# A one-core DLRM tower: a new order of the software pipeline's steps, with throttled weight loads

## The diff under test

In step i the expansion of unit i still opens the step, but the Gram matrix and the shuffle are now those of unit i-1: Gram directly after the expansion, shuffle after the contraction. ScalarE's and VectorE's copies for them move along. The flat layer of a tile, its five products, is spread over steps k=0 (two, at the end) and k=1 (three); top2, top1, x_sums and a few setup operations move to other places. The first weight loads wait for one another instead of being queued at once. The four dense products alternate between banks pg and ph instead of taking pg, ph and the two banks of pv, and the expansion of unit 0 no longer waits for them; the Gram matrix of unit 0 does.

```diff
@@ -233,7 +233,7 @@
         def d_bank(o):
-            return (pg[:, :], ph[:, :], pv[:, 0, :], pv[:, 1, :])[o]
+            return (pg[:, :], ph[:, :])[o % 2]
         def z_out():
@@ -268,16 +268,21 @@
             sp.dma_start(w1s[:, KD:KW, :], w1[:, KD:KW, :]).then_inc(ld_wr, 16)
+            sp.wait_ge(ld_wr, 16)
             for q in range(4):
+                if q:
+                    sp.wait_ge(placed, 16 * q)
                 n, lo = (NK, NK) if q < 3 else (NK - 1, NK + 1)
                 at = PR * ((q + 1) % 4)
                 sp.dma_start(wb[PR * q:PR * q + PR, 0:n, :], wlt[at:at + PR, lo:lo + n, :]).then_inc(placed, 16)
             sp.dma_start(wb[3 * PR:P, NK - 1, :], wlt[3 * PR:P, NG - 1, :]).then_inc(placed, 16)
+            sp.wait_ge(placed, 16 * 5)
             for q in range(4):
+                if q:
+                    sp.wait_ge(merged, 16 * q)
                 lo = 0 if q < 3 else 1
                 at = PR * ((q + 1) % 4)
                 sp.dma_start(mw[PR * q:PR * q + PR, 0:NK, :], wlt[at:at + PR, lo:lo + NK, :]).then_inc(merged, 16)
-            sp.wait_ge(placed, 16 * 5)
             for r in range(NM - 1):
                 at = PR * ((r + 1) % 4) + NM
                 sp.dma_start(wb[r:P:PR, 0:NK, :], wlt[at:at + NM, (r + 1) // 4, :].rearrange("(g q) d -> q g d", q=4)
@@ -369,7 +374,6 @@
                 if u == 0:
                     pe.wait_ge(setup_v, V["ws9r"])
-                    pe.wait_ge(dense_ready, KH)
                 else:
                     pe.wait_ge(t_ready, 2 * u)
                 for s in range(2):
@@ -392,7 +396,10 @@
                     pe.wait_ge(setup_a, AS["xt"])
                     pe.wait_ge(setup_a, AS["ones"])
                 if u:
-                    pe.wait_ge(zq_ready, u)
+                    pe.wait_ge(z_ready, u)
+                    pe.wait_ge(zx_ready, u)
+                else:
+                    pe.wait_ge(dense_ready, KH)
                 for s in range(2):
                     for j in range(UR):
                         b = t * TILE + s * HALF + UR * m + j
@@ -510,6 +517,8 @@
             def dense_rows(o):
                 if o == 0:
                     pe.wait_ge(ld_wr, 16)
+                if o >= 2:
+                    pe.wait_ge(dense_ready, o - 1)
                 for c in range(KR):
                     mm = pe.matmul(d_bank(o), w1s[:, KD + c, o * P:(o + 1) * P], dts[:, c, :],
                                    start=(c == 0), stop=(c == KR - 1))
@@ -549,56 +558,54 @@
                 if 0 <= i < NU:
                     expand_bias(i)
                     expand(i)
+                if 0 <= i - 1 < NU:
+                    gram(i - 1)
                 if 0 <= i + 1 < NU:
                     contract(i + 1)
-                if 0 <= t and k == 0:
-                    flat_linear(t, 0)
                 if 0 <= t and k == 1:
-                    flat_linear(t, 3)
-                    flat_linear(t, 4)
+                    flat_linear(t, 2)
                 if 0 < t and k == 2:
                     top2(t - 1, 2)
                     top2(t - 1, 3)
                 if 0 <= t and k == 3:
                     top1(t, 0)
-                    top1(t, 1)
                 if i in (2, 3):
                     zx_weights(2 * i - 4)
+                if 0 <= i - 1 < NU:
+                    shuffle(i - 1)
                 if 0 <= i + 2 < NU:
                     transposes(i + 2)
-                if 0 <= t and k == 0:
-                    flat_linear(t, 1)
-                if 0 < t and k == 1:
-                    top2(t - 1, 0)
+                if 0 <= t and k == 1:
+                    flat_linear(t, 3)
                 if 0 <= t and k == 2:
                     z_transposes(t)
                 if 0 <= t and k == 3:
-                    top1(t, 2)
-                if i == -1:
-                    x_sums()
+                    top1(t, 1)
                 if 0 <= i + 2 < NU:
                     quadratic(i + 2)
-                if 0 <= i < NU:
-                    gram(i)
                 if i in (-2, -1):
                     dense_rows(2 * i + 4)
                     dense_rows(2 * i + 5)
                 if 0 <= t and k == 0:
-                    flat_linear(t, 2)
-                if 0 < t and k == 1:
+                    flat_linear(t, 0)
+                    flat_linear(t, 1)
+                if 0 < t and k == 0:
+                    top2(t - 1, 0)
                     top2(t - 1, 1)
+                if 0 <= t and k == 1:
+                    flat_linear(t, 4)
                 if 0 < t and k == 2:
                     top3(t - 1)
                 if 0 <= t and k == 3:
+                    top1(t, 2)
                     top1(t, 3)
+                if i == 1:
+                    x_sums()
                 if i in (2, 3):
                     zx_weights(2 * i - 3)
-                if 0 <= i < NU:
-                    shuffle(i)
+            flat_linear(NT - 1, 2)
             flat_linear(NT - 1, 3)
             flat_linear(NT - 1, 4)
-            top2(NT - 2, 0)
-            top2(NT - 2, 1)
             top2(NT - 2, 2)
             top2(NT - 2, 3)
             top1_dense()
@@ -761,36 +768,36 @@
             x_affine()
             for i in range(-2, NU + 1):
                 t, k = i // UPT - 1, i % UPT
+                if i == 2:
+                    x_sums_copy()
                 if 0 <= i < NU:
                     squares(i, 0)
                     squares(i, 1)
                 if 0 <= t and k == 2:
                     std_o(t)
+                if 0 <= i - 1 < NU:
+                    zq_base(i - 1)
+                if 0 <= i < NU:
+                    std_y(i)
                 if 0 <= i + 1 < NU:
                     wt_copy(i + 1)
-                if 0 <= i < NU:
-                    std_y(i)
-                if i == 0:
-                    x_sums_copy()
                 if 0 <= i + 2 < NU:
                     embt_copy(i + 2)
+                if 0 <= i - 1 < NU:
+                    z_copy(i - 1)
+                    zx_copy(i - 1)
+                if 0 < t and k == 0:
+                    relu1_tile(t - 1)
+                if 0 < t and k == 2:
+                    relu2(t - 1)
+                if 0 <= i + 2 < NU:
+                    std_rows(i + 2)
                 if i == -2:
                     dense_copy(0)
                     dense_copy(1)
                 if i == -1:
                     dense_copy(2)
                     dense_copy(3)
-                if 0 < t and k == 0:
-                    relu1_tile(t - 1)
-                if 0 < t and k == 2:
-                    relu2(t - 1)
-                if 0 <= i < NU:
-                    zq_base(i)
-                if 0 <= i + 2 < NU:
-                    std_rows(i + 2)
-                if 0 <= i < NU:
-                    z_copy(i)
-                    zx_copy(i)
                 if i == 2:
                     scale_merged(0)
                     scale_merged(1)
@@ -798,6 +805,7 @@
                     scale_merged(3)
                 if i == 3:
                     scale_x_rows()
+                if i == 4:
                     zx_weights_copy()
             relu2(NT - 2)
             std_o(NT - 1)
@@ -1056,6 +1064,8 @@
                 if 0 <= i < NU:
                     var_y(i, 0)
                     var_y(i, 1)
+                if 0 <= i - 1 < NU:
+                    zq_merge(i - 1)
                 if 0 <= t and k == 2:
                     normalise(t)
                 if 0 <= i < NU:
@@ -1063,15 +1073,11 @@
                     scale_y(i, 1)
                 if 0 <= i + 2 < NU:
                     products(i + 2)
-                if 0 <= i < NU:
-                    zq_merge(i)
-                if 0 <= i + 2 < NU:
                     scale_rows(i + 2)
                 if i == -2:
                     spread_wsi_rest()
-                if i == -1:
+                if i == 0:
                     merge_mask()
-                if i == 0:
                     z_weights()
                 if i == 1:
                     merged_scales()
```

## The computation

```python
e = jnp.stack([tbl_0[ids[:, 0]], ..., tbl_25[ids[:, 25]]], axis=1)
x = layer_norm(dense_t @ Wd.T, gd, bd)
y = layer_norm(jnp.einsum('bnd,ed->bne', e, Ws), gs, bs)
y = jnp.einsum('bne,pn->bep', y, Wsi)
y = jnp.swapaxes(layer_norm(y, gsi, bsi), 1, 2)
T = jnp.concatenate([x[:, None, :], y], axis=1)
Z = jnp.einsum('bnd,bmd->bnm', T, T)
z = layer_norm(Z[:, TRIL_I, TRIL_J] @ Wl.T, gl, bl) * mask
h = jnp.concatenate([z, dense_t], axis=1)
h = jnp.maximum(h @ W_top1 + b_top1, 0.0)
h = jnp.maximum(h @ W_top2 + b_top2, 0.0)
y = h @ W_top3
```

## The kernel as it stood

| | |
|---|---|
| median of the runs | 197.18 us |
| profiled execution, its own time | 196.67 us |
| its span | 194.9 us |
| PE busy / PEld / DVE / ACT / POOL | 152.3 / 103.6 / 114.9 / 72.1 / 103.1 us |
| share of the ending chain: PE, DVE, ACT, issue, DMA, POOL | 52, 18, 9, 9, 6, 4% |

### Its profile

One profiled execution on the slowest core, in us unless ns is written; L12 is line 12 of the kernel. 1 busy time (PEld: TensorE's weight loads), 2 busy tenths in 40 slices (PEclk: granted clock), 3 DMA queues, 4 the chain that ended last, 5 costly groups with the idle time before them and its releaser, 6 DMA issues.

```text
span 194.9 us, 5295 instructions
## 1 busy us (share of the span) xinstructions
PE 152.3 (78%) x2211; PEld 103.6 (53%) x2211; DVE 114.9 (59%) x268; ACT 72.1 (37%) x185; POOL 103.1 (53%) x112
## 2 busy tenths in 40 slices
PE   0362396985849897989778999998999996959794
PEld 0261253334435564545466866665875665644593
DVE  0838124338789818675688765779868567460500
ACT  2007102244334282725245263364445534311111
POOL 5777777877777777777777777787000000000000
PEclk9999999999699999999999999999999999799969
DMA  5999553434346111111111111111000000000000
GB/s 164 379 210 219 103 123 94 111 110 123 95 130 185 34 29 30 27 27 24 30 30 28 27 28 27 30 32 27 10 3 0 3 3 0 3 2 3 0 0 0
DMA packets 6965, 12.21 MB, mean 63 GB/s; under 512 B 2445, under 2 KB 2701, under 8 KB 6718
## 3 DMA queue, kind: packets, MB, share of 16 engines
q1 hardware_dynamic: 3614, 8.47, 15.7%
q0 software_dynamic: 3328, 3.41, 9.0%
HBM read 11.87 MB, written 0.00 MB: 61 GB/s over the span
## 4 chain that ended last, share of the span: by engine, by line
PE 52%; DVE 18%; ACT 9%; issue 9%; DMA 6%; POOL 4%; SPq 0%; ACTq 0%; POOLq 0%; DVEq 0%
PE pg L400 7%; PE pv L385 6%; PE po L429 5%; PE pq L343 5%; DVE vary L837 5%; DMA emb<-table,idx 4%; PE pw L363 4%; PE pg L415 4%; DVE tt L847 4%; POOL emb L318 3%; PE ph L460 3%; ACT sq L642 3%; PE pv L377 2%; PE po L536 2%; PE ph L472 2%
## 5 line engine op out<-in xcount | busy, mean ns | idle before, releaser
L318 POOL DMA_INDIRECT emb<-table,idx x104 | 100.5, 966 | 31.8 <-issue 31.4
L837 DVE TENSOR_REDUCE vary<-sq 128x16 f32<-128x512 f32 x32 | 20.5, 681 | 19.0 <-ACT sq L642 18.9
L363 PEld LDWEIGHTS pw<-sel,emb 128*128 128x128 f32 x128 | 18.9, 190 | 14.8 <-issue 8.3
L363 PE MATMUL pw<-sel,emb 128*128 128x192 f32 (+4 forms) x128 | 21.9, 314 | 1.9 <-DVE emb L829 1.9
L642 ACT ACTIVATE sq<-pv 128x512 f32<-128x512 f32 x32 | 17.3, 593 | 12.9 <-PE pv L385 12.8
L343 PE MATMUL pq<-g,embt 128*128 128x128 f32 x104 | 16.4, 300 | 7.1 <-ACT embt L625 6.9
L847 DVE TENSOR_TENSOR tt<-pv,invy 128x512 f32<-128x512 f32 x32 | 20.6, 686 | 0.6
L343 PEld LDWEIGHTS pq<-g,embt 128*128 128x128 f32 x104 | 13.7, 202 | 13.2 <-ACT embt L625 11.0
L385 PE MATMUL pv<-wt,wvf 64*128 64x512 f32 x64 | 17.7, 633 | 0.0
L817 DVE TENSOR_TENSOR prod<-pq,emb 128x384 f32<-128x384 f32 (+1 forms) x16 | 9.4, 589 | 13.7 <-PE pq L343 10.5
L654 ACT ACTIVATE zq<-pg 128x144 f32<-128x144 f32 x16 | 4.6, 290 | 34.4 <-PE pg L400 34.4
(11 more groups left out here) (138 smaller groups left out, 211.3 us busy)
## 6 DMA issues: line engine op xcount, KB each, us to landing
wl<-wlt SPq DMA_DIRECT2D x8, 256.0 KB, 2.8
emb<-table,idx POOLq DMA_INDIRECT x104, 2.6
mw<-wlt SPq DMA_DIRECT2D x4, 256.0 KB
wb<-wlt SPq DMA_DIRECT2D x3, 256.0 KB, 8.6
w1s<-w SPq DMA_DIRECT2D x3, 256.0 KB, 2.7
b_sb<-pack_b SPq DMA_DIRECT2D x1, 648.5 KB, 5.0
dts<-denset SPq DMA_DIRECT2D x1, 512.0 KB, 5.4
w1s<-w SPq DMA_DIRECT2D x1, 512.0 KB, 7.5
```

What stands on the lines that cost most here:

```text
L318: pool.indirect_dma_start(emb[:, k, :], None, table, bass.IndirectOffsetOnAxis(ap=idx[:, k:k + 1], axis=0)).then_inc(gathered[u], 16)
L363: mm = pe.matmul(pw[(t * UPT + mm_) % 2][:, (lo - UR * mm_) * PR:(hi - UR * mm_) * PR], lhs, sel[:, c, lo - b0:hi - b0, :].rearrange("p j ...
L837: dve.tensor_reduce(vary[u % 2][:, s * UR:(s + 1) * UR], sq[:, s, :].rearrange("p (b q) -> p b q", q=PR), AX.X, ALU.add).then_inc(vary_rea ...
```

## Expected

TensorE was taken to set the pace from 42 us on; the start's gain was lost to the wait for wl, and 197.2 less 8 us of idle time was given as 189.5 us, between 183.5 and 196.

## Measured

Slower: a run takes 4.4% more time than it did.

The changed kernel takes 205.57 us (median, 204.18 to 207.46) against 196.59 us for the kernel before in the same runs: a ratio of 1.0436, 95% interval 1.0339 to 1.0534. It is slower by 4.4%. Ratios and their intervals leave out runs more than 1.5% above the fastest of their kernel, while medians are of all runs.

A forecast was written before the change was run, and what follows sets the result against it.

The forecast's parts named there:

- The step on the loads: Weight loads at the start: seven new waits at about 2.8 us, less queue time, put wl complete near 63 us.
- the lead from an earlier start: Start: the first unit's last gather lands some 5 us earlier, but this is lost again waiting for wl in step 2.
- steps 2 to 4 come out level: Steps 2 to 4: TensorE stands for wl until about when it did this work before, so no net gain or loss.
- The strongest other way: Step 2: wl lands 10 us later than estimated, the pipeline stands for all of it, 199 us; any slower result had 0.12.
- The gain in the steps: Steps after 88 us: Gram and shuffle a step later, waits covered by other matmuls; 7 to 8 of about 10 us back.
- its busy time is the floor: TensorE from 42 us on: busy for 129.6 of 152.9 us, no matmul removed, so only idle time can be won back.
- the 5 foreseen: Start: the first unit's last gather, which takes 8.6 us to land, should land some 5 us earlier with throttled loads.

## Review

### Why the prediction was wrong

**The main cause.** The weight loads, now made to wait for one another, hold up TensorE: they cost 11.2 of the 16 us between the predicted 189.5 and the measured 205.6 us. (A step here is one turn of the software pipeline; wl are the flat layer's weights.) The folding of the flat layer's weights in step 2 needs all eight loads of wl, and these were complete at 67.6 us instead of 52.4. TensorE reached the folding at 52.8 us and stood for 14.9 us. With only the loads put back as they were, the kernel took 194.4 us instead of 205.6; with only the loads' waits added to the kernel before, its runs took 199.4 to 204.6 us against 193.5 to 198.5 (ratio 1.029, interval 1.010 to 1.047). So the loads cost time in either order of the steps. The other 5.0 us are a copy that the change moved (below): with it put back as well, the kernel took 189.4 us.

**The step on the loads was mis-sized.** The prediction had seen the chain: seven new waits of one load each put wl later, and the folding waits for it. It estimated wl at 63 us, and concluded that the lead from an earlier start would be lost, but that steps 2 to 4 come out level. The waits were worth more than they were given. Seven waits at 2.8 us are 19.6; the seven loads waited for after w1 took 3.0 to 3.6 us each, 22.6 in sum, and w1 in front of them another 6.5, until 10.5 us. wl began 17.5 us later and was complete 15.2 us later, not 11. So the folding began 6.7 us after the time it had before (67.7 against 61.0 us): the lead of 9 us which the pipeline had at step 2 was lost, as foreseen, and step 3 began 8.3 us late on top. The strongest other way was given as 199 us for wl another 10 us later than estimated; less than 5 of those 10 us came, and even with the moved copy put back the kernel took 198.2 us, so that way was under-priced. The Trainium skill, page "DMA: Bandwidth & Descriptors", section "Anatomy of one DMA — SWDGE (gpsimd) path", gives a transfer that GpSimd issues a fixed part of about 2.0 us beside bytes over 436 GB/s; for 256 KB that is an estimate of 2.6 us. The loads here are issued by SyncE, and those of 256 KB that were waited for measured 2.7 to 4.2 us, 2.7 only late in the stretch: the figure is near the lowest of them, and the others were above it.

**The clock was left out.** The prediction put nothing on what a stand does to TensorE's clock. After the stand the granted clock over the next 9 us was 0.68 (the lower level is 1.2 GHz, the upper 2.4), and the four matmuls of the folding took 3.75 us instead of 1.88. The four matmuls behind the late copy also took 3.75 us, at a granted clock of 0.50. That is 1.9 us each time, on top of the wait.

**One move of the change was not priced at all.** The copy of the folded weights went from the end of step 3 to the end of step 4, while the first two flat products still lie in step 4. They now wait 2.84 us for it and run at the lower clock. With the copy moved back alone the kernel took 198.2 us instead of 205.6; by the traces 4.9 us of that are the copy's, and 1.6 are an earlier wl in that execution. With the loads as before, the same move took the kernel from 194.4 to 189.4 us.

**The gain in the steps was mostly not there.** The prediction took 7 to 8 us from the idle time of TensorE after 88 us, on the view that its busy time is the floor. (Its sum, 197.2 less 8, is 189.2 and not 189.5; nothing hangs on that.) With loads and copy put back, 3.9 us came after 88 us: the nine steps 5 to 13 went from 71.2 to 70.8 us, and 3.5 us came from step 14 on. In the changed kernel itself the same two stretches gave 0.3 and 3.4 us. In the nine steps the copies behind the Gram matrix were mostly covered as foreseen (that wait fell from 3.2 to 1.0 us), but other dependent pairs took their place: TensorE's waits for the transposed and the scaled rows of a unit rose from 0.6 to 3.0 us, and the busy time of the same matmuls grew from 65.2 to 66.8 us. The trace does not settle whether those longer busy times are real or come from how the profile sets a matmul's end. The Trainium skill, page "Perfetto Trace Analysis", section "Identifying the Most-Contended Engine", says that matmul busy time is a poor measure of the distance from the engine's limit; the growth of 1.6 us in unchanged work is in keeping with it. At the end of the pipeline it was the clock, which the prediction had not counted: the kernel before fell to the lower clock twice there, and in the traces of all kernels with the new order it stayed at the upper. The last 24 matmuls of top1 took 4.4 us before and 2.8 with the new order, 1.6 of the 3.5 us, and the other stretch at the lower clock (3.4 us long) cost, by an estimate, another 1.7.

**What was right.** The first unit's gathers land earlier with throttled loads: its transposes began at 17.3 us instead of 22.1, 4.8 us against the 5 foreseen. The new order is a gain by itself: with loads and copy put back the kernel took 189.4 us, a ratio of 0.972 (0.960 to 0.984) to the kernel before. That this time lies next to the predicted 189.5 is chance: the change as it was took 205.6, and the gain came in the main from elsewhere than argued. In the traces 5.0 of 8.7 us were there when the first expansion began, where the prediction had seen no gain from the order, and 3.5 came from step 14 on, at the end of the pipeline. Which of the smaller moves gave the 5.0 (two banks for the dense products, the later sum over the dense rows, the first expansion that no longer waits) was not tried apart.

The parts add up in the spans: -8.7 us for the order and the banks, +10.3 for the throttled loads, +4.9 for the copy and +1.6 for the spread of wl between two executions make +8.1, and the spans differ by 8.3. Each part is read from one execution of each kernel, and executions of one kernel spread by about 2 to 5 us (193.5 to 198.5 us for the kernel before), so the parts are not exact to a microsecond or two.

### What to carry to other kernels

Before loads are made to wait for one another, find the first engine that blocks in program order on the last of them, and compare two times: when it will get there and when the data will; a change that speeds up the start makes such a wait longer, not shorter. Price a wait of TensorE with its aftermath: the work right behind it ran at half speed here. In a diff that moves many things, look up for each moved producer which consumer stood behind it, the small copies too: one copy placed a step later cost 4.9 us.

### What the runs showed of the hardware

Throttling helped what it was next to and hurt what came last. From 5 to 10 us the kernel before moved 375 GB/s and the changed one 346; from 10 to 20 us it was 209 GB/s with all loads queued at once and 106 with one load at a time. In the three kernels with queued loads TensorE could start on the first unit's gathers at 21.7 to 22.1 us, in the three with throttled loads at 17.3 to 18.1 us. The price was that the loads went by one after the other, each of 256 KB in 2.7 to 4.2 us.

TensorE's four 512-column matmuls took 1.88 us at the upper clock and 3.73 to 3.75 us in the changed kernel's two stretches behind a stand of 14.9 us and of 2.8 us; a stand of 9.6 and one of 11.5 us in other kernels gave the same. That a stand as short as the one ahead of the flat products cost as much as the long one was not expected. But it did not come alone: from 88.0 to 93.2 us TensorE had been busy for only 3.3 of 5.2 us, at a granted clock of 1.00, and the clock was at 0.50 from 94.0 us, less than 1 us into the stand. In the long stand, behind 3.2 us without idle time, it was still 1.00 from 55 to 56 us, and 0.50 from 57 us. The changed kernel's window of those products (columns as above) shows the lower clock from end to end:

```profile
96.10:99.80 3.70, 3.69 (x5) 1.16 (x6) 0.00 (x0) 0.00 (x0) 2.79 (x4) 0.50 0.15 31
```
